# One-hots of layer 1 moved from GpSimd to VectorE, and running totals updated for all heads at once

## The edit

The one-hots of a batch of layer 1 and the integer indices of its gathers are made on VectorE, by a copy and one comparison over 4 x 128 columns, between the second bend and the subtraction of the maxima. GpSimd's loop keeps the gathers and the products. The running totals of four heads are shrunk by one multiplication, with the factors broadcast over 65 columns each, and added to by one addition; each was one instruction a head before. With one head the code is as before.

```diff
-                    for h in range(heads):
-                        own = slice(h * (each + 1), (h + 1) * (each + 1))
-                        ins = dve.scalar_tensor_tensor(total[k][:, own], total[1 - k][:, own], shrink[b][:, k * heads + h:k * heads + h + 1],
-                                                       ps_s[:, k, own], ALU.mult, ALU.add)
-                    ins.then_inc(total_ready, 1)
+                    if heads == 1:
+                        dve.scalar_tensor_tensor(total[k][:, :], total[1 - k][:, :], shrink[b][:, k:k + 1],
+                                                 ps_s[:, k, 0:W], ALU.mult, ALU.add).then_inc(total_ready, 1)
+                        return
+                    dve.tensor_tensor(by_head(total[k][:, :], each + 1), by_head(total[1 - k][:, :], each + 1),
+                                      at(shrink[b], k, heads).unsqueeze(2).to_broadcast([P, heads, each + 1]), ALU.mult)\
+                        .then_inc(total_shrunk, 1)
+                    dve.wait_ge(total_shrunk, n + 1)
+                    dve.tensor_tensor(total[k][:, :], total[k][:, :], ps_s[:, k, 0:W], ALU.add).then_inc(total_ready, 1)
...
-            ends = ((3, fall), add(0), late, add(1)) if UNITS > 1 else (late, (0, hot[1]), (3, fall), add(0), add(1))
+            ends = ((0, hot[1]), (3, fall), add(0), late, add(1)) if UNITS > 1 else (late, (0, hot[1]), (3, fall), add(0), add(1))
...
     def gather(self, pool):
-        skewed(pool, (0, lambda q, i, b: self.g.hot(pool, q, i, b, self.pool_tick)), (0, lambda q, i, b: self.g.gather_batch(pool, q, b)),
-               (2, lambda q, i, b: self.multiply(pool, q)))
+        skewed(pool, (0, lambda q, i, b: self.g.gather_batch(pool, q, b)), (2, lambda q, i, b: self.multiply(pool, q)))
 
     def hot(self, dve, q, i, b):
-        pass
+        self.g.hot(dve, q, i, b)
```

More of the change, by code:

```diff
@@ L2711, in gat_edges @@
         total_ready = s.sem("total_ready")
+        total_shrunk = s.sem("total_shrunk")
         flushed = s.sem("flushed")
```

## The program it belongs to

```python
e = x_l[src] + x_r[dst] + (ea @ W_e).reshape(-1, H, C)
e = jnp.where(e > 0, e, NEG_SLOPE * e)
logits = jnp.einsum('ehc,hc->eh', e, att)
m = jax.ops.segment_max(logits, dst, num_segments=N)
a = jnp.exp(logits - m[dst])
denom = jax.ops.segment_sum(a, dst, num_segments=N)
alpha = a / denom[dst]
out = jax.ops.segment_sum(x_l[src] * alpha[..., None], dst, num_segments=N)
```

## The kernel as it stood

| what | value |
|---|---|
| median of three runs | 8137.7 us |
| profiled execution: its time, its span | 8152.64 us, 8151.1 us |
| layer 1 edge stage, 3300 to 4300 us: VectorE busy | 885.69 us |
| the same: GpSimd busy | 773.33 us |
| the same: TensorE busy, granted clock | 725.28 us, 0.94 of full speed |
| the same: ScalarE busy | 585.27 us |
| VectorE's reduction L3022 waiting for GpSimd's product in it | 7.7 us |
| VectorE's L2756 waiting for TensorE's L2834 in it | 69.5 us |
| GpSimd's product L3017 waiting for VectorE's bend L3000 in it | 63.0 us |

### One profiled run, no edit

The page is one execution under the profiler, slowest core; times in us unless marked ns, Lnnn a source line. Parts: engine busy times, 40 slices in busy tenths (PEclk is TensorE's granted clock), DMA queues, the critical chain, the costliest instruction groups (busy, mean ns, idle before and its releaser), DMA issues. The chain is left out here.

```text
span 8151.1 us, 122237 instructions
## 1 busy us (share of the span) xinstructions
PE 5654.3 (69%) x24908; PEld 4117.8 (51%) x24909; DVE 4572.6 (56%) x15021; ACT 2821.4 (35%) x7539; POOL 3234.3 (40%) x3976
## 2 busy tenths in 40 slices
PE   3333477787745586777775388859998996667665
PEld 2112255555444585555554266535445775555555
DVE  6334766666541357888888488863223115556513
ACT  0000255555411243555554111103332333555411
POOL 2664366666523204777774300023330002455312
PEclk7555688888757558999998599979997997777677
DMA  8111233333405321222222355533540002444333
GB/s 320 41 43 40 60 93 94 97 101 96 95 17 173 96 67 53 59 58 57 58 57 51 73 183 173 177 126 115 148 141 12 15 8 68 108 107 114 70 127 121
DMA packets 863554, 756.93 MB, mean 93 GB/s; under 512 B 412972, under 2 KB 759078, under 8 KB 862898
## 3 DMA queue, kind: packets, MB, share of 16 engines
q1 hardware_dynamic: 675362, 393.51, 17.2%
q0 software_dynamic: 129344, 307.12, 13.3%
q10 hardware_dynamic: 58576, 53.63, 1.9%
HBM read 541.05 MB, written 215.01 MB: 93 GB/s over the span
## 5 line engine op out<-in xcount | busy, mean ns | idle before, releaser
L960 POOL DMA_INDIRECT l3e_rows<-table,l3e_idx x440 | 424.5, 965 | 1062.3 <-DVE l3e_onehot L917 923.4
L960 POOL DMA_INDIRECT l0e_rows<-table,l0e_idx x440 | 431.9, 982 | 448.4 <-DVE l0e_onehot L917 304.7
L3341 PE MATMUL l2d_ps<-l2d_wide,net_work 128*128 128x512 f32 (+3 forms) x1400 | 552.4, 551 | 10.0 <-DVE l2d_wide L3385 7.7
L2834 PE MATMUL l1e_ps_row<-net_ident,l1e_logit 128*128 128x128 f32 x1760 | 307.6, 323 | 307.3 <-DVE l1e_logit L3022 266.0
L2845 PE MATMUL l3e_ps_s<-l3e_weighted,l3e_onehot 128*128 128x257 f32 x880 | 348.9, 563 | 236.9 <-ACT l3e_weighted L2892 129.5
L960 POOL DMA_INDIRECT l1e_rows<-table,l1e_idx x440 | 433.6, 985 | 196.9 <-issue 94.8
L1191 PE MATMUL l0e_ps_w<-l0e_wf,l0e_hidT 128*128 128x256 f32 x1760 | 486.7, 438 | 3.6 <-DVE l0e_hidT L1132 3.6
L1181 PE MATMUL l0e_ps_h<-l0e_rbfT,l0e_wf 64*128 64x512 f32 x440 | 277.5, 760 | 279.2 <-DMA l0n_w<-in_L_gnn_W_in2f 211.1
L1191 PEld LDWEIGHTS l0e_ps_w<-l0e_wf,l0e_hidT 128*128 128x128 f32 x1760 | 380.8, 222 | 173.9 <-issue 108.2
L2890 ACT ACTIVATE l1e_weighted<-l1e_rows,l1e_power 128x64 f32<-128x64 f32 x1760 | 463.0, 334 | 14.7 <-ACT l1e_power L2881 7.0
L2834 PEld LDWEIGHTS l1e_ps_row<-net_ident,l1e_logit 128*128 128x128 f32 x1760 | 236.7, 163 | 384.5 <-issue 289.5
(11 more groups left out here) (726 smaller groups left out, 15308.6 us busy)
## 6 DMA issues: line engine op xcount, KB each, us to landing
counts<-l1f_total ACTq DMA_DIRECT2D x384, 128.0 KB
l2d_counts<-counts SPq DMA_DIRECT2D x312, 128.0 KB, 2.5
l2d_counts<-counts POOLq DMA_DIRECT2D x288, 128.0 KB, 2.9
l1fg_w_in<-in_L_ffn_W SPq DMA_DIRECT2D x32, 1024.0 KB
l1fg_w_out<-in_L_ffn_W SPq DMA_DIRECT2D x32, 1024.0 KB
records_by_dst<-l0n_blank_dst SPq DMA_DIRECT2D x1, 32560.0 KB
l3e_rec<-records_by_dst SPq DMA_DIRECT2D x110, 296.0 KB
l0e_rec_dst<-in_edge_attr SPq DMA_DIRECT2D x110, 192.0 KB
```

The source lines that it names most:

```text
L960: pool.indirect_dma_start(at(self.rows[b], k, self.width), None, self.table, bass.IndirectOffsetOnAxis(self.idx[b][:, k:k + 1], 0)).then_i ...
L2834: ins = pe.transpose(ps_row[:, side, lo:lo + P], logit[b][:, c:c + 1].to_broadcast([P, P]), net.ident[:, :])
L3341: pe.matmul(ps[0:k_in, n % 2, 0:width(g)], lhsT, wide[k % WIDE][:, 0:width(g)], start=t == 0, stop=False)\
```

## Expected

VectorE, 88.6% busy, was taken to bound the layer 1 edge stage. After the change 9.6, 8.0 and 0.9 us make a loop of 18.5 us, 7.0 more, times 110 batches 770 us: 8900 us, range 8740 to 9080.

## On the chip

Change in run time: +8.9%.

The changed kernel takes 8873.16 us (median of 8 runs, 8831.01 to 8880.0) against 8142.51 us (8 runs) of the kernel before: a ratio of 1.0887 worked out from all the runs (the quotient of the two medians is 1.0897), 95% interval 1.0866 to 1.0908. It is slower, by some 730 us. Its profiled execution took 8849.8 us, its span is 8848.3 us.

A forecast was written before the change was run, and what follows sets the result against it.

The forecast's parts named there:

- The main cause: Layer 1 edge stage: the new order of one-hot, gathers, products and reductions puts the gathers into VectorE's loop, 770 us over 110 batches.
- The forecast loop: One layer 1 batch after the change: 18.5 us, 7.0 us more than before.
- The stretch from the finished one-hot to the end of the reductions: Layer 1 batch, through GpSimd's gathers and products to VectorE's reductions: some 9.6 us.
- Copy and comparison: One-hot work added to VectorE in each layer 1 batch: 0.69 us, say 0.9 us with the copy.
- The rest of the loop: VectorE from the end of the reduction to the end of the second bend: 8.0 us without the bends' stretch.
- a lower clock: TensorE, less busy, may be granted a lower clock, adding time; no size given, it widens the range upward.
- The bends: VectorE, layer 1: the second bend, stretched by GpSimd's product (mean of both 1.29 us), may fall back to 0.69.
- The totals: VectorE's running totals: two instructions over 260 columns take an estimated 0.75 us, against 0.86 us for four.
- The rival in the prediction: Layer 1: the wait is hidden and VectorE alone bounds the loop, 8080 us; faster by over 0.2% given 3%.

## Looking back

### Why the prediction was right, and which terms were off

The change moved the one-hot and the gather indices of a batch from GpSimd to VectorE, behind VectorE's second bend, and updated the totals by two broadcast instructions. The prediction was 8900 us, within 8740 to 9080; measured were 8873 us, 8.9% over the 8143 us of the kernel before.

**The main cause, as forecast.** Each engine runs its program in order. After the change, VectorE makes the one-hot of batch t after the bends of t-2; GpSimd's gathers of t wait for that one-hot and stand ahead of its products of t-2; VectorE's reductions of t-2 wait for those products. What had run side by side became one closed loop through both engines; this is what made the kernel slower. VectorE's idle before the reductions went from 9.8 us (in 1200 us of the stage, 104 batches) to 645.6 us (in 1900 us, 103 batches), and a batch from 11.70 to 18.36 us. It was shown by undoing the order alone: with the products put ahead of the gathers on GpSimd the slowdown fell from 8.9% to 2.4%; with the one-hot put at the head of VectorE's turn, gathers still first on GpSimd, to 1.8%; with two of the four gathers behind the products a batch fell by 2.55 us, twice the 1.27 us from one gather to the next. With the old totals put back in the changed kernel the ratio stayed at 1.088: the two-step totals have no part in it that is clear of the noise. With the one-hot at the head of VectorE's turn and the old totals it was 1.0033, so VectorE's added work is not the cause either.

**The sum, term by term.** The forecast loop of 18.5 us against 18.36 measured hides errors that cancel, and that they do is luck.
- The stretch from the finished one-hot to the end of the reductions was put at 9.6 us and took 8.8 us in one batch of the changed kernel (one-hot done at 3906.88, reductions at 3915.65). The terms that the prediction names for it (0.8 us to the first gather, 5.4 to the first product, two products of 1.27, half of 1.27 for the last reduction) add up to 9.4 and not 9.6. The 5.4 us from first gather to first product, read from the kernel before, held an idle of 0.61 us ahead of the product; here it was 4.75 us (3907.68 to 3912.43).
- Copy and comparison were put at 0.9 us and took 0.8 us (3906.11 to 3906.88).
- The rest of the loop, reductions to bends, was put at 8.0 us and is then 18.36 - 8.8 - 0.8 = 8.8 us. The term left out of the sum was the wait for the maxima: VectorE's idle before them rose from 115.6 us in 104 batches to 205.4 us in 103, 0.9 us a batch. 0.6 us of that was ended by TensorE's transposes of the logits; the other 0.3 has no wait in the profile, and its cause is open. The prediction named a lower clock as a risk but gave it no time. The granted clock fell from 0.93 to 0.74, TensorE having come down from 73% to 53% busy, and these transposes went from 321 to 407 ns in the mean. How much of the 0.9 us that makes was not isolated.
- The bends did fall from 1.29 to 0.69 us, as forecast, worth 131 us in 110 batches.

Scaled from those stretches to 110 batches: 679 us more idle before the reductions, 97 us more before the maxima, 88 us for copy and comparison, less 131 us on the bends, together 733 us; the stage grew by 727 us.

**The totals: the wrong step.** The prediction held that two instructions of 260 columns, taken at about half the time of 512 columns, take 0.75 us in place of 0.86. The pair takes 0.87 us when no product runs beside it: 0.42 us each, and the second waits for the first. Worse, it took the form of the instruction for harmless. Each old instruction read the old total from SBUF, the sums from PSUM and its factor as one value a partition; four of them took 0.86 us beside a product of GpSimd, and the longest of all 880 took 288 ns. The new multiplication reads totals and broadcast factors as two tensors in SBUF, and took 1.42 us beside a product against 0.42 us alone. In the kernel before, with only this edit, the time rose by 0.6% (0.4 to 0.8); with the one-hot at the head of VectorE's turn it made 1.5% of difference (ratio 1.0179 with it, 1.0033 without). The Trainium skill, page "SBUF — State Buffer", section "Who interferes with whom", says that a VectorE instruction with two SBUF inputs contends with a GpSimd instruction that reads SBUF, and one with at most one SBUF input, outside the two-port modes, does not. The trace agrees on both: the bend, which reads e twice, took 0.68 us alone and up to 2.5 us beside a product, and the join, with one input in PSUM, never over 0.69 us.

**Was the other side near?** The rival in the prediction, that VectorE alone bounds the stage and the time is 8080 us, would have needed the one-hot elsewhere. Even so placed, and with the old totals, the kernel took 1.0033 of the time before: the five instructions taken off GpSimd, 2.5 us a batch, bought no time. In the kernel before, VectorE had waited for GpSimd's products only 9.8 us in 1200. The Trainium skill, page "Perfetto Trace Analysis", section "Optimizing Scalar/DVE Operations", warns that VectorE and GpSimd share a read port, so that moving operations between them might not help. This run is in line with the outcome; whether the shared port is the reason no run shows. In the changed kernel the order cost more than any hold-up beside a product.

### What to carry to other kernels

When work moves from one in-order engine to another, write down both engines' programs with the batch of each step, and follow the semaphores round once. If the moved step sits late in its new engine and its consumer sits early in the other's queue, all that stands behind the consumer joins the loop; here a swap of two entries was worth 6.5% of the kernel, and busy times, which fell on both engines for nearly the same work, showed none of it. Before several instructions are fused by a broadcast, see which operands now come from SBUF and what GpSimd runs at that moment: fewer instructions with the same busy time can be slower in place.

### What the runs showed of the hardware that was not expected

- Even an instruction of 16 columns is held for the rest of a GpSimd product: with the products ahead of the gathers VectorE's clamp, a tensor-scalar with source and destination in SBUF, starts 0.61 us after the second product and takes 1037 ns in the mean. In the kernel before it starts 0.07 us ahead of the product (3704.43 against 3704.50) and keeps its 175 ns. The same section of the Trainium skill on SBUF names tensor_scalar among the operations that can take the shared ports; the trace agrees.
- The hold works the other way too: a product that started 0.18 us after the one-hot comparison took 1.62 us, not 1.27. That the comparison held it is read from the overlap alone and was not isolated. Which of the two gives way does not follow from which starts first in the profile. In the kernel before a bend that started 0.21 us ahead of a product was the one lengthened, to 2.05 us, and the product took 1.28:

```profile
3702.27 2.05 DVE L3000 SCALAR_TENSOR_TENSOR l1e_e<-l1e_e 128x512 f32<-128x512 f32 x1
...
3702.48 1.28 POOL L3017 TENSOR_TENSOR l1e_e<-l1e_e,l1x_att 128x512 f32<-128x512 f32 x1
```

- With VectorE waiting longer, TensorE was busy for a smaller share of the time and its granted clock fell. Over the same 1000 us of the stage it was busy for 725 us at a clock of 0.94 before, 528 us at 0.74 in the changed kernel, 608 us at 0.81 with two gathers behind the products, 695 us at 0.85 with the products first, and 726 us at 0.92 with the one-hot first and the old totals. A wait between two engines can so be paid a second time on a third; how much it was here was not isolated.
